# Seven batches sorted instead of six, their first groups begun sooner, and the scores of two row tiles in one bank

## The diff under test

Row tiles 1 and 0 put their scores side by side into one bank, so that a step has three groups of scores, and the two slots are taken by turns over all steps. Batch 6 is sorted as well, so 35 sorted tiles in nine groups, and only batch 7 is dense. The table of where sorted tiles start is made twice: a first part, of 16 tiles that are full after batch 5, during batch 6, and the rest during batch 7, where the places are found a step sooner. The first four groups are loaded as soon as the first part is known. The work after the last step is put in a fixed new order, in which the transposes and layers of groups 0 to 2 lie between the last transposes and projections of the attention; the last power of the dense batch comes before the last group's. At the start, GpSimd splits wv later, and there are two more warming matmuls. A Gelu on a small tile comes before the first sorted rows are copied. The tensors of the second part shrink (not shown).

```diff
-    DENSE = (B - 2, B - 1)
-    SORTED = (B - 2) * NT
+
+    DENSE = (B - 1,)
+    SORTED = (B - 1) * NT
     WORK = SORTED + E - 1
+    AHEAD = 4 * NT
...
-        ORDER = {3: 0, 2: 1, 1: 2, 0: 3}
+
+        ORDER = {3: 0, 2: 1, 1: 2, 0: 2}
+
+        MAXIMA = {(3, 0): 1, (3, 1): 2, (2, 0): 3, (2, 1): 4, (1, 0): 6, (0, 0): 6, (1, 1): 8, (0, 1): 8}
+
+        def scores_at(g, i, h):
+            at = 2 * P if i == 0 else 0
+            return s_bank[(3 * g + ORDER[i]) % 2][h][:, at:at + (i + 1) * P]
...
+        def places_at(b):
+
+            return 4 if b == B - 1 else 5
...
-            sp.wait_ge(rows_sent, 16 * SORTED)
+            sp.wait_ge(rows_sent, 16 * (SORTED - NT))
             for n in range(RING // NT):
                 for k in group_tiles(n):
                     load_tile(n, k)
-            for n in range(RING // NT, GROUPS):
-                for k in group_tiles(n):
-                    load_rows(n, k)
             sp.wait_ge(k_psum, B * PAIRS)
             sp.dma_start(w_all[:, :, :], experts[0:E * P, :].rearrange("(e p) k -> p e k", p=P)).then_inc(experts_loaded, 16)
+            sp.wait_ge(rows_known, 2)
+            sp.wait_ge(rows_sent, 16 * SORTED)
...
+            pool.wait_ge(early_split, 3)
...
-            invert_deviation(B - 1)
+            def last_rstd():
+                pool.wait_ge(last_step, 4)
+                pool.tensor_tensor(rstd_last[:, :], var_last[:, :], minus_half[:, :], ALU.pow).then_inc(rstd_last_ready, 1)
+
+
             second_rstd(0)
             for n in range(GROUPS):
                 send_out(n, slice(0, NT - 1))
-                if n == 4:
-                    last_rstd(0)
+                if n == 1:
+                    invert_deviation(B - 1)
+                if n == GROUPS - 2:
+                    last_rstd()
                 if n + 1 < GROUPS:
                     second_rstd(n + 1)
-                else:
-                    last_rstd(1)
                 send_out(n, slice(NT - 1, NT))
...
+            def scores(g, p, tiles):
+
+                par = p % 2
                 parts = ((q_lo, k_hi), (q_hi, k_lo), (q_hi, k_hi))
-                for n, (a, c) in enumerate(parts):
-                    for h in range(2):
-                        r = slice(h * D, (h + 1) * D)
-                        last = pe.matmul(s_bank[slot][h][:, 0:w], a[r, par, t], c[r, par, 0:w], start=(n == 0),
-                                         stop=(n == 2))
+                for i in tiles:
+                    t = slice(i * P, (i + 1) * P)
+                    for n, (a, c) in enumerate(parts):
+                        for h in range(2):
+                            r = slice(h * D, (h + 1) * D)
+                            last = pe.matmul(scores_at(g, i, h), a[r, par, t], c[r, par, 0:(i + 1) * P], start=(n == 0),
+                                             stop=(n == 2))
                 last.then_inc(s_psum, 1)
...
-                    pe.wait_ge(exp_ready, 8 * g - 2)
+                    pe.wait_ge(exp_ready, 8 * g - 4)
...
                 pe.wait_ge(exp_ready, 8 * g + 2)
-                scores(par, 1, 0)
+                scores(g, p, (1, 0))
                 if before:
                     outputs_of(g - 1, p_last)
-                pe.wait_ge(exp_ready, 8 * g + 4)
-                scores(par, 0, 1)
...
-            for n in range(8):
+            for n in range(10):
...
+            top_transposes(last_g, PAIRS - 1)
+
+            pe.wait_ge(exp_ready, 8 * last_g + 4)
             transpose_rows(0)
+            pe.wait_ge(o_split, B * PAIRS - 2)
+            project_out(j_bank, range(0, 2))
+            next_transposes(last_g, PAIRS - 1)
+            first_layer(0)
+            last_transposes(last_g, PAIRS - 1)
+            transpose_rows(1)
+            second_layer(0)
             outputs_of(last_g, PAIRS - 1)
-            first_layer(0)
-            transpose_last(0)
-            transpose_chosen(0)
+            first_layer(1)
+            project_out(j_bank, range(2, 5))
+            second_layer(1)
+            transpose_rows(2)
+            project_out(j_bank, range(5, 6))
+            project_out(j_bank, range(6, 7))
             pe.wait_ge(o_split, B * PAIRS)
-            project_out(j_bank, range(PAIRS - 1, PAIRS))
+            project_out(j_bank, range(7, 8))
             add_inputs(j_bank, B - 1)
-            for n in range(1, GROUPS + 2):
+            first_layer(2)
+            transpose_rows(3)
+            pe.wait_ge(y_copied, B)
+            transpose_out()
+            second_layer(2)
+            first_layer(3)
+            transpose_rows(4)
+            second_layer(3)
+            first_layer(4)
+            transpose_last()
+            transpose_chosen()
+            all_first(0)
+            all_first(1)
+            spread(0)
+            spread(1)
+            for n in range(5, GROUPS + 1):
+                e = 2 * (n - 4)
                 if n < GROUPS:
                     transpose_rows(n)
-                if n == 4:
-                    transpose_last(1)
-                    transpose_chosen(1)
-                if n <= E:
-                    all_first(2 * n - 2)
-                    all_first(2 * n - 1)
-                if n == 1:
-                    pe.wait_ge(y_copied, B)
-                    pe.wait_ge(x1T_copied, 1)
-                    pe.wait_ge(chosenT_ready, 2)
-                    transpose_out()
-                if n <= GROUPS:
-                    second_layer(n - 1)
-                if n <= E:
-                    spread(2 * n - 2)
-                    spread(2 * n - 1)
+                if e < E:
+                    all_first(e)
+                    all_first(e + 1)
+                second_layer(n - 1)
+                if e < E:
+                    spread(e)
+                    spread(e + 1)
                 if n < GROUPS:
                     first_layer(n)
-                if n >= 2:
-                    all_second(2 * n - 4)
-                    all_second(2 * n - 3)
+                if e <= E:
+                    all_second(e - 2)
+                    all_second(e - 1)
...
+            tiles_3(last_g)
+
+            act.activation(warm[:, :], zeros[:, :], ACT.Gelu)
             copy_rows(0)
+            tiles_2(last_g)
+            gelus(0)
...
-                mask_scores(g, p, 1, 1)
+                mask_scores(g, p, 0, 0)
...
-                    if p == 4:
+                    if p == places_at(b) - 1:
                         choose_rest(b - 1)
-                    if p == 5 and b - 1 not in DENSE:
+                    if p == places_at(b):
                         find_places(b - 1)
-                    if p == 5 and b - 1 in DENSE:
-                        normalise_last(b - 1)
-                if b == DENSE[0]:
-                    if p == 6:
-                        count_tiles()
-                    if p == 7:
-                        find_rows()
-                mask_scores(g, p, 0, 0)
+                if b == B - 1 and p == 0:
+                    count_taken()
+                if b >= B - 2:
+                    if p == places_at(b) + 1:
+                        count_tiles(b - B + 2)
+                    if p == places_at(b) + 2:
+                        find_rows(b - B + 2)
+                mask_scores(g, p, 1, 1)
                 mask_scores(g, p, 0, 1)
...
             add_bias(0)
+            second_stats(0)
             split_o(last_g, PAIRS - 1)
             add_bias(1)
+            finish_rows(0)
+            second_stats(1)
+            add_bias(2)
+            finish_rows(1)
             copy_r(B - 1)
             first_stats(B - 1)
             moments(B - 1)
-            for n in range(1, GROUPS + 1):
-                if n == 6:
-                    finish_last(0)
+            second_stats(2)
+            normalise_last(B - 1)
+            finish_rows(2)
+            choose_first(B - 1)
+            choose_rest(B - 1)
+            add_bias(3)
+            second_stats(3)
+            add_bias(4)
+            mask_all(0)
+            mask_all(1)
+            finish_rows(3)
+            for n in range(5, GROUPS):
+                e = 2 * (n - 4)
                 second_stats(n - 1)
-                if n == 1:
-                    normalise_last(B - 1)
-                mask_all(2 * n - 2)
-                mask_all(2 * n - 1)
-                if n == 2:
-                    choose_first(B - 1)
-                if n == 3:
-                    choose_rest(B - 1)
-                if n + 1 < GROUPS:
-                    add_bias(n + 1)
-                if n == 6:
-                    store_last(0)
+                if e < E:
+                    mask_all(e)
+                    mask_all(e + 1)
+                add_bias(n)
                 finish_rows(n - 1)
-            finish_last(1)
-            store_last(1)
+            finish_last()
+            second_stats(GROUPS - 1)
+            finish_rows(GROUPS - 1)
+            store_last()
```

(149 more changed lines are left out.)

199 lines of the change are left out of this document (82 added, 117 removed).

## What the kernel has to compute

```python
q, k, v = (einsum('ntc,hdc->nhtd', x, w) for w in (w_q, w_k, w_v))
a = softmax(where(causal, -inf, einsum('nhtd,nhsd->nhts', q, k) / 8))
x = layernorm(x + einsum('nhts,nhsd->nthd', a, v).reshape(n, t, -1) @ w_o)
idx = argmax(softmax(x @ Wg + bg), axis=-1)
h = gelu(einsum('th,ehi->tei', x, W1) + b1, approximate=False)
y = einsum('tei,eih->teh', h, W2) + b2
out = layernorm(x + take(y, idx))
```

## The kernel as it stood

| | |
|---|---|
| measured, median of three | 755.75 us |
| the profiled execution | 752.02 us, span 750.3 us |
| TensorE (PE) busy | 728.9 us, 97% |
| VectorE (DVE) busy | 557.5 us, 74% |
| ScalarE (ACT) busy | 531.6 us, 71% |
| GpSimd (POOL) busy | 384.1 us, 51% |
| chain that ended last | PE 92%, DVE 3%, POOL 1% |
| first rows stored by GpSimd | at 693.77 us |

### One profiled run, no edit

The page is one execution under the profiler, slowest core; times in us unless marked ns, Lnnn a source line. Parts: engine busy times, 40 slices in busy tenths (PEclk is TensorE's granted clock), DMA queues, the critical chain, the costliest instruction groups (busy, mean ns, idle before and its releaser), DMA issues.

```text
span 750.3 us, 15388 instructions
## 1 busy us (share of the span) xinstructions
PE 728.9 (97%) x5105; PEld 510.8 (68%) x5105; DVE 557.5 (74%) x1987; ACT 531.6 (71%) x1546; POOL 384.1 (51%) x687
## 2 busy tenths in 40 slices
PE   6999999999999999999999999999999999999993
PEld 5666676667666676667666676667666676666772
DVE  3877758886788758875888758875888868965884
ACT  4888858886688858886788858886788758855440
POOL 5676634555254624554354634553454624441876
PEclk9999999999999999999999999999999999999997
DMA  9997000000000000000000000000000153021511
GB/s 318 297 296 233 3 1 1 2 8 8 1 1 1 16 1 2 2 8 8 2 1 1 16 1 1 1 8 9 2 1 1 37 153 94 13 85 53 142 49 30
DMA packets 22654, 35.78 MB, mean 48 GB/s; under 512 B 2457, under 2 KB 13729, under 8 KB 22576
## 3 DMA queue, kind: packets, MB, share of 16 engines
q1 hardware_dynamic: 20528, 31.38, 14.5%
q0 software_dynamic: 1760, 3.17, 1.3%
q10 hardware_dynamic: 288, 0.26, 0.1%
HBM read 13.94 MB, written 21.31 MB: 47 GB/s over the span
## 4 chain that ended last, share of the span: by engine, by line
PE 92%; DVE 3%; POOL 1%; issue 1%; ACT 1%; DMA 1%; POOLq 0%; ACTq 0%; DVEq 0%
PE bank L568 21%; PE bank L575 20%; PE bank L583 19%; PE bank L545 10%; PE bank L546 8%; PE bank L547 8%; PE bank L599 1%; PE bank L837 1%; PE bank L809 1%; POOL out L520 1%; PE bank L774 1%; DMA wk_raw<-in_wkT 1%; DVE out_sb L1290 0%; PE bank L782 0%; DVE h_last L1297 0%
## 5 line engine op out<-in xcount | busy, mean ns | idle before, releaser
L454 POOL TENSOR_SCALAR probs<-probs,rsums 128x512 f32<-128x512 f32 (+3 forms) x512 | 267.2, 538 | 321.9 <-DVE rsums L1044 314.2
L1038 DVE CUSTOM_DVE_ANT_0 bank<-bank,mask 128x512 f32<-128x512 f32 (+3 forms) x512 | 246.7, 503 | 76.7 <-PE bank L568 76.4
L884 ACT ACTIVATE probs<-bank,negmax 128x512 f32<-128x512 f32 (+3 forms) x512 | 267.6, 532 | 28.9 <-DVE negmax L1038 28.7
L575 PE MATMUL bank<-ident,probs 128*128 128x128 f32 x1280 | 175.0, 275 | 1.7 <-POOL probs L454 1.0
L1052 DVE COPY pT<-bank 128x512 f32<-128x512 f32 (+1 forms) x192 | 123.5, 643 | 71.5 <-PE bank L575 71.5
L575 PEld LDWEIGHTS bank<-ident,probs 128*128 128x128 f32 x1280 | 145.5, 140 | 35.8 <-DVE pT L1052 14.5
L583 PE MATMUL bank<-pT,v_sb 128*64 128x512 f32 (+3 forms) x1024 | 152.0, 439 | 0.1
L583 PEld LDWEIGHTS bank<-pT,v_sb 128*64 128x64 f32 x1024 | 68.1, 136 | 77.5 <-issue 59.2
L890 ACT ACTIVATE pT<-bank 128x512 f32<-128x512 f32 (+2 forms) x192 | 94.2, 491 | 33.8 <-PE bank L575 30.2
L884 ACT ACTIVATION_READ_ACCUMULATOR probs<-bank,negmax 128x1 f32 x512 | 107.2, 209 | 0.0
L568 PE MATMUL bank<-k_hi,q_lo 64*128 64x512 f32 (+3 forms) x512 | 102.6, 397 | 2.2 <-DVE k_lo L1048 1.5
(11 more groups left out here) (171 smaller groups left out, 977.8 us busy)
## 6 DMA issues: line engine op xcount, KB each, us to landing
sorted_rows<-fill SPq DMA_DIRECT2D x1, 16770.0 KB, 62.8
w_tile<-in_experts SPq DMA_DIRECT2D x31, 192.5 KB, 2.5
xs<-sorted_rows SPq DMA_DIRECT2D x31, 64.5 KB, 1.9
xT<-in_xT SPq DMA_DIRECT2D x1, 1792.0 KB, 10.3
w_all<-in_experts SPq DMA_DIRECT2D x1, 1540.0 KB, 8.2
wv_raw<-in_wvT SPq DMA_DIRECT2D x1, 512.0 KB, 4.8
wo_raw<-in_wo SPq DMA_DIRECT2D x1, 512.0 KB, 11.7
out<-out_last SPq DMA_DIRECT2D x2, 256.0 KB
```

Source lines behind the costliest of these rows:

```text
L454: pool.tensor_scalar(rows, rows, rsums[:, par, i, h:h + 1], 1.0, ALU.mult, ALU.mult).then_inc(normed, 1)
L575: last = pe.transpose(t_bank[t_no][:, n * P:(n + 1) * P], probs[:, par, h, at:at + P], ident[:, :])
L884: act.activation(probs[:, par, h, rows_of(i)], s_bank[slot][h][:, 0:w], ACT.Exp, scale=-1.0, bias=negmax[:, par, i, h:h + 1], accum_out=su ...
L1038: dve.tensor_tensor_reduce(out=s, in0=s, in1=mask[:, S - w:S], scale=-1.0, scalar=-MASKED, op0=ALU.add, op1=ALU.min, accum_out=negmax[:, p ...
```

## Expected

The prediction took TensorE to bound the attention steps and GpSimd's stores the tail. Its terms, -11.5 for the first store, +6.4, +3, -3, -1 and about -1, made -7 us: 748.5 us, range 741 to 754.

## Timing with the edit

The edit saved 1.5% of the run time.

The changed kernel takes 742.86 us, the median of four runs (742.12 to 744.96), against 755.8 us of the four runs of the kernel before taken beside it: ratio 0.9849, 95% interval 0.9804 to 0.9894. The kernel before spreads widely: on later visits to the chip it took 752.94 us (25 runs) and 752.36 us (15 runs), and all its runs lie between 750.15 and 757.85 us. The two profiled executions took 752.02 and 743.46 us, spans 750.3 and 741.7 us. Against the later medians of before the changed kernel is 10.1 and 9.5 us faster, though these were not taken beside it.

What follows compares the result with a forecast made beforehand.

Steps and rivals of the forecast that it cites:

- That the tail ends on GpSimd, and that TensorE's saving is mostly hidden behind its stores: Tail: GpSimd's 31 stores run from 693.77 to 744.39 us almost without pause; TensorE's 15 us are mostly hidden behind.
- That the gain is how much sooner the first store starts: Tail: first store near 682 us, -11.5 us, with the first group's transposes moved up by about 6 us.
- That the longer chain of stores costs 6.4 us and its pauses 3 more: Tail on GpSimd: 35 stores and nine groups cost +6.4 us; pauses while VectorE works on moments and masks, +3.
- That 3 us are won behind the last store, since the dense batch is stored beside the last group: End of the tail: 6 us of a power, four scalings and the dense store stood behind the last store; -3.
- That the steady steps win nothing: Attention steps: TensorE busy 250.00 of 250 us, every score matmul kept, no such wait in the rows; gain nothing.
- That the last step wins 1 us and the early load of the Gelu table another: Last attention step: tile 0's masks come earlier, -1 us; early load of the Gelu table, about -1 us.
- That tables made twice and the earlier counting may stall TensorE: Last two batches: TensorE stalls, and fixed sorted/dense alternation idles GpSimd; near 760 us. Slower by over 1%: 0.06.

## Afterwards

### Why the prediction was right in its direction, and wrong about the tail

The forecast was 748.5 us, 7 us less than the 755.75 before, with a range of 741 to 754; the kernel took 742.86, near the lower end, and 8.6 us less than before by the two traces. The direction was right, and more of the gain came than was forecast.

The main cause is TensorE's shorter work in the tail: one batch fewer goes through all eight experts, TensorE is busy 17.9 us less from 664 to 742 us of the span (53.90 against 71.84), and its last matmul ends at 722.0 instead of 738.8 us. When 13.8 us of dense matmuls were put back into the changed kernel, it took 755.58 us, 12.7 more than without, and the gain was gone. This saving reaches the end only together with the early start of the sorted groups. With seven batches sorted but no group begun before the attention's last projection, the kernel took 750.11 us, 7.2 more than the changed one. The early start in a kernel that still has two dense batches was not run.

- *That the tail ends on GpSimd, and that TensorE's saving is mostly hidden behind its stores.* This step failed. It was read from a row of stores with almost no pauses. With seven of the 31 stores left out the kernel before took 752.05 us, ratio 0.9994 (0.9965 to 1.0024), and GpSimd waited 3.80 and 2.33 us for VectorE in the middle of the tail, whose rows follow TensorE. In a trace of the kernel before with only the changed start, the first store came 2.2 us sooner, but TensorE lost 1.5 us to a drop of its clock, and the end came 0.6 us sooner, as TensorE's did. What holds of the step is its last part: over the last 16 us of stores before, and the last 25 us of the changed kernel's, GpSimd makes no pause over 0.31 us. With eight of 35 stores left out the changed kernel's span fell by 2.0 us of about 10 (one run), but a wait for VectorE's scaling took the place of most stores that were left out, so this says little of what a faster GpSimd would give there.
- *That the gain is how much sooner the first store starts.* Half right. The first store started at 677.56 us, not near 682, 16.2 us sooner than before and not 11.5. It is needed: with no group begun before the last projection the first store came at 688.82 us, and GpSimd's 35 stores and their powers ran without a pause for 54.2 us, VectorE and TensorE waiting for them; that kernel's ratio to before was 0.9962 (0.9945 to 0.9979). But it is not enough: when the dense matmuls were put back the stores began just as early (677.76 us) and the kernel was no faster than before. The early start keeps GpSimd from becoming the limit, the lost dense batch keeps TensorE from being it.
- *That the longer chain of stores costs 6.4 us and its pauses 3 more.* Near: first to last store took 58.7 instead of 50.6 us, 8.1 more where 9.4 were forecast.
- *That 3 us are won behind the last store, since the dense batch is stored beside the last group.* Mis-sized: 5.4 us lie behind it (736.3 to 741.7), against 5.9 before. The dense store did leave the end, at 733.10 us, but the last scattered rows take that long themselves.
- *That the steady steps win nothing.* Wrong by a little. No wait of any size goes, but the step falls from 9.51 to 9.46 us. Alone in the kernel before, the grouping gave ratio 0.9974 (0.9953 to 0.9995), some 2 us. The groups of score matmuls before and after show where. Row tile 0's first ones no longer follow another kind of matmul and take 218 instead of 324 ns; tile 3's take 495 instead of 442 ns, which gives half of it back.

```profile
L568 PE MATMUL bank<-k_hi,q_lo 64*128 64x512 f32 x128 | 28.5, 442 | 1.5 <-DVE k_lo L1048 1.5
...
L568 PE MATMUL bank<-k_hi,q_lo 64*128 64x128 f32 x128 | 20.9, 324 | 0.7 <-ACT probs L884 0.7
```

```profile
L593 PE MATMUL bank<-k_hi,q_lo 64*128 64x512 f32 x128 | 31.8, 495 | 1.5 <-DVE k_lo L1078 1.5
...
L593 PE MATMUL bank<-k_hi,q_lo 64*128 64x128 f32 x128 | 14.2, 218 | 0.0
```

- *That the last step wins 1 us and the early load of the Gelu table another.* The first is near: before, TensorE waited 1.04 and 0.32 us around the last transposes, and in the changed kernel one wait of 0.49 us is left there. The second is not shown. The load itself takes 1.28 us on ScalarE, at 682.78 us before and at 666.62 after, with TensorE's wait of 0.49 us right behind it. No run takes either apart.
- The start of the program was left out of the sum. In the traces the changed kernel is 1.06 us ahead at the first output, but kernels with the same start differ by up to 2.8 us there; alone the new start gave ratio 0.9982 (0.9957 to 1.0006), which leaves open whether it is there in the times.
- *That tables made twice and the earlier counting may stall TensorE*, the way to a slower kernel. There was a small stall: of a lead of 3.50 us at the 55th step 2.19 were left at the 63rd, most of it lost in one wait of 1.52 us.

From the traces the account is: 2.2 us ahead when the last step begins, 14.6 us less from there to TensorE's last matmul (57.3 instead of 71.9), 8.2 us given back behind it, because two groups of sorted rows are still to be normalised and stored where before the dense batch stood last; together 8.6 us.

### What to carry to other kernels

An engine with few pauses need not be the limit: ask what it would wait for if its own work shrank, or take some of that work out and see whether the end moves. Look, too, at what such a cut uncovers: here a wait of 1.19 us took the place of a store of 1.28 us wherever GpSimd did set the pace. Where two engines are nearly full side by side, a change may have to relieve both, one by less work and the other by an earlier start; here less work without the earlier start gave ratio 0.9962. Measure the time behind the main engine's last instruction as well, since a shorter main chain can leave a longer drain: here 8 of 17 us.

### What the runs showed of the hardware

At the start GpSimd's copies and VectorE's split of the first x met before the change. GpSimd's copy of wv ran from 6.09 to 7.13 us before, and starts at 7.12 us after. VectorE took twice as long for the same instruction beside it; before and after:

```profile
6.29 1.39 DVE L1048 TENSOR_TENSOR xT_parts<-xT,xT_parts 128x512 fp32r<-128x512 f32 x1
```

```profile
6.37 0.69 DVE L1078 TENSOR_TENSOR xT_parts<-xT,xT_parts 128x512 fp32r<-128x512 f32 x1
```

The Trainium skill (SBUF — State Buffer, section SBUF: two separate sides) has VectorE with two SBUF inputs and GpSimd share one pair of ports as an exclusive lock; the 1.39 us with GpSimd's copy beside it and the 0.69 us without agree.

TensorE's clock is not the same from run to run at the same place. In the changed kernel TensorE waited 1.98 us for the chosen experts, ran at 0.50 of its clock (1.2 of 2.4 GHz) right after, and the first four matmuls of the dense first layer took 3.58 instead of 1.88 us; the stretches of TensorE alone (busy, granted clock, DMA share, GB/s) are

```profile
690.00:692.00 2.00, 0.37 (x4) 1.00 0.65 179
692.00:694.00 2.00, 1.65 (x6) 0.70 0.69 199
694.00:696.00 2.00, 2.00 (x3) 0.50 0.58 150
```

and with the dense matmuls done three times over, behind the same wait of 1.98 us, the clock stayed up:

```profile
692.55 0.60 PE L813 MATMUL bank<-ident,chosen_last 128*8 128x128 f32 x4 [1.98 <-DVE chosen_last L1158]
692.99 1.88 PE L824 MATMUL bank<-x1T_last,w_all 128*128 128x512 f32 x4
```

```profile
694.00:696.00 2.00, 2.00 (x7) 1.00 0.53 106
```

The Trainium skill (TensorE: Matmul & The Clock Gate, section What's actually happening) says that an idle array falls to the lower clock and that the moment of the change varies from run to run; these two traces agree. A third one does not fit an idle array. In the kernel before with only the changed start the clock fell while TensorE was busy throughout, behind pauses of only 0.45 and 0.21 us some 2 to 3 us earlier; the kernel before made the same pauses (0.46 and 0.21 us) and kept its clock:

```profile
692.00:694.00 2.00, 2.00 (x13) 0.68 0.68 197
```

In the changed kernel the drop costs 3.6 - 1.9 = 1.7 us of the tail where it falls:

```profile
692.79 3.58 PE L823 MATMUL bank<-x1T_last,w_all 128*128 128x512 f32 x4
```

With the drop gone, putting back 13.8 us of matmuls would move TensorE's end by 13.8 - 1.7 = 12.1 us; it moved by 12.2.
